# Bias set-up of a two-layer graph network: row sums on GpSimd, two matmuls per power in the cube steps, edge sort in the one-pass type

**Trace summary.** The page is one execution under the profiler, slowest core; times in us unless marked ns, Lnnn a source line. Parts: engine busy times, 40 slices in busy tenths (PEclk is TensorE's granted clock), DMA queues, the critical chain, the costliest instruction groups (busy, mean ns, idle before and its releaser), DMA issues.

```text
span 436.1 us, 5866 instructions
## 1 busy us (share of the span) xinstructions
PE 406.4 (93%) x2029; PEld 340.2 (78%) x2029; DVE 295.0 (68%) x840; ACT 146.8 (34%) x343; POOL 67.7 (16%) x72
## 2 busy tenths in 40 slices
PE   2899999999999899999999999999999999997655
PEld 2787876889868787888888888888888888895335
DVE  5979675677863794476447943774479446789884
ACT  2462322332123453333134533331245333412521
POOL 4000000001404021033050110330401003122000
PEclk9999999999999999999999999999999999999968
DMA  7800000000014000000260000002500000000202
GB/s 225 310 2 0 0 3 0 2 0 2 0 48 129 17 2 1 2 0 2 72 207 10 0 0 0 0 1 71 195 23 0 2 0 3 0 2 0 96 0 98
DMA packets 14055, 16.62 MB, mean 38 GB/s; under 512 B 1616, under 2 KB 9168, under 8 KB 14032
## 3 DMA queue, kind: packets, MB, share of 16 engines
q1 hardware_dynamic: 12288, 13.05, 9.0%
q0 software_dynamic: 1024, 3.15, 2.3%
q10 hardware_dynamic: 720, 0.13, 0.2%
HBM read 8.99 MB, written 7.34 MB: 37 GB/s over the span
## 4 chain that ended last, share of the span: by engine, by line
PE 78%; DVE 15%; ACT 2%; issue 1%; POOL 1%; DMA 1%; ACTq 0%; DVEq 0%; POOLq 0%
PE bank L408 23%; PE bank L410 22%; PE bank L409 22%; PE bank L634 2%; DVE B L1081 2%; PE bank L546 2%; DVE stats L1195 1%; DMA lr<-in_d 1%; DVE lr L1084 1%; DVE X L1081 1%; PE bank L428 1%; PE bank L481 1%; POOL rows L381 1%; PE bank L676 1%; PE bank L675 1%
## 5 line engine op out<-in xcount | busy, mean ns | idle before, releaser
L1081 DVE TENSOR_TENSOR X<-bank,X 128x128 f32<-128x128 f32 (+4 forms) x104 | 41.5, 401 | 53.7 <-ACT B2h L798 34.4
L408 PE MATMUL bank<-Zh,Vh 128*128 128x384 f32 x192 | 66.6, 347 | 2.5 <-DVE B2l L1081 2.5
L409 PE MATMUL bank<-Zl,Vh 128*128 128x384 f32 x192 | 64.9, 338 | 0.0
L410 PE MATMUL bank<-Zh,Vl 128*128 128x384 f32 x192 | 64.9, 338 | 0.0
L408 PE MATMUL bank<-MT_hi,x0h 128*128 128x512 f32 x128 | 52.3, 409 | 0.0
L410 PE MATMUL bank<-MT_hi,x0l 128*128 128x512 f32 x128 | 50.7, 396 | 0.0
L409 PE MATMUL bank<-MT_lo,x0h 128*128 128x512 f32 x128 | 50.5, 394 | 0.0
L814 ACT ACTIVATE Vh<-bank 128x512 fp32r<-128x512 f32 x48 | 28.2, 594 | 59.7 <-PE bank L410 47.2
L408 PEld LDWEIGHTS bank<-Zh,Vh 128*128 128x128 f32 x192 | 36.0, 188 | 7.0 <-DVE B2l L1081 5.0
L798 ACT ACTIVATE B<-bank 128x128 f32<-128x128 f32 x64 | 17.6, 275 | 65.9 <-PE bank L410 65.9
L1081 DVE TENSOR_TENSOR Vl<-bank,Vh 128x512 fp32r<-128x512 f32 x32 | 22.0, 686 | 25.5 <-ACT Vh L814 25.5
(11 more groups left out here) (286 smaller groups left out, 820.8 us busy)
## 6 DMA issues: line engine op xcount, KB each, us to landing
X<-in_x SPq DMA_DIRECT2D x4, 1024.0 KB, 8.2
x_rows<-X SPq DMA_DIRECT2D x12, 256.0 KB, 2.4
out<-X SPq DMA_DIRECT2D x3, 1024.0 KB, 4.8
A<-in_adj SPq DMA_DIRECT2D x2, 512.0 KB, 4.8
out<-X SPq DMA_DIRECT2D x1, 512.0 KB, 3.6
out<-X SPq DMA_DIRECT2D x2, 256.0 KB, 3.1
rows<-x_rows,gidx POOLq DMA_INDIRECT x12, 4.2
irow<-in_src SPq DMA_DIRECT2D x1, 128.0 KB, 10.2
```

The lines of the kernel that those rows point to most:

```text
L408: pe.matmul(o, ah, bh, start=start, stop=False)
L409: pe.matmul(o, ah, bl, start=False, stop=False)
L410: return pe.matmul(o, al, bh, start=False, stop=stop)
L1081: return dve.tensor_tensor(o, x_, y_, op)
```

**Old kernel.**

- median of 3 runs: 439.2 us (438.24 to 439.4)
- the profiled execution's own time: 438.04 us
- its span in the trace: 436.1 us
- mean granted TensorE clock: 0.986
- PE, weight loads: 406.4 us (93%), 340.2 us (78%)
- DVE, ACT, POOL: 295.0 us (68%), 146.8 us (34%), 67.7 us (16%)
- chain that ended last: PE 78%, DVE 15%, ACT 2%

**Computes.**

```python
def _L0_gnn_ref(x, adj_mx, alpha_train, w, d, fc_in_w, fc_in_b, vt):
    h = jnp.einsum('bnd,ed->bne', x, fc_in_w) + fc_in_b
    ...
    def euler_step(h, _):
        ax = jnp.einsum('nm,bmd->bnd', adj_mx, h)
        f = alph * 0.5 * (ax - h) + h @ w_eff - h + x0
        return (h + dt * f, None)
    h, _ = jax.lax.scan(euler_step, h, None, length=N_STEPS)
    return h
def _L1_gnn_ref(H, W_lin, W_val, a, W_out, A0, src, dst):
    ...
    m = jax.ops.segment_max(e_t, src, num_segments=n)
    ex = jnp.exp(e_t - m[src])
    denom = jax.ops.segment_sum(ex, src, num_segments=n)
    attn = ex / denom[src]
    ...
h = jnp.maximum(_layernorm(x, axis=-1), 0.0)
x = x + _L0_gnn_ref(h, adj, ...)
h = jnp.maximum(_layernorm(x, axis=-1), 0.0)
x = x + _L1_gnn_ref(h, ..., adj, src, dst)
```

**Modification.** GpSimd adds the eight tiles (four of the high and four of the low part) of M into one 128x512 tile, then those of M²; ScalarE rounds each sum to float32r and GpSimd takes the remainder. `setup_bias_first` then has 5 matmuls. In the cube step the high and low parts of the four rows stand side by side in one stationary operand U, so that there are two matmuls per tile of M³; the two halves of the result are added where the rows are turned back, in `setup_bias_columns(1)`, by two float32 matmuls for one transpose, and in `setup_bias_sum`, through `crow`. The tiles of the edge sort (`perm`, `ecolb`, and a copy `colr` of `colf`) become float32r.

```diff
+            usplit = sb("usplit", [P, 4, N], F32R, sums_scope)
+            uacc = sb("uacc", [P, 2, N], F32, sums_scope)
...
-            Uh = sb("Uh", [P, NT, Q * BLOCKS], F32R, middle_scope)
-            Ul = sb("Ul", [P, NT, Q * BLOCKS], F32R, middle_scope)
+            U = sb("U", [P, NT, Q * BLOCKS], F32R, middle_scope)
...
-            ecolb = sb("ecolb", [P, 2, ET, P], F32, middle_scope)
-            perm = sb("perm", [P, ET, E], F32, middle_scope)
+            ecolb = sb("ecolb", [P, 2, ET, P], F32R, middle_scope)
+            perm = sb("perm", [P, ET, E], F32R, middle_scope)
...
         @block.gpsimd
...
+            for j, (mh, ml) in enumerate(((M1h, M1l), (M2h, M2l))):
+                acc = uacc[:, j, :]
+                pool.wait_ge(S.mt_lo, (j + 1) * NT)
+                pool.tensor_tensor(acc, mh[:, 0, :].bitcast(F32), ml[:, 0, :].bitcast(F32), ALU.add).then_inc(S.u_acc, 1)
+                for t in range(1, NT):
+                    for i, m in enumerate((mh, ml)):
+                        pool.wait_ge(S.u_acc, j * (2 * NT - 1) + 2 * t - 1 + i)
+                        pool.tensor_tensor(acc, acc, m[:, t, :].bitcast(F32), ALU.add).then_inc(S.u_acc, 1)
+            for j in range(2):
+                pool.wait_ge(S.u_hi, j + 1)
+                pool.tensor_tensor(usplit[:, 2 * j + 1, :], uacc[:, j, :], usplit[:, 2 * j, :].bitcast(F32), ALU.subtract).then_inc(S.u_lo, 1)
...
         @block.tensor
             def setup_bias_first():
                 pe.wait_ge(S.mt_lo, 2 * NT)
-                n = 0
-                for j, parts in enumerate(([onesr[:, :]], [M1h, M1l], [M2h, M2l])):
-                    for m in parts:
-                        for t in range(NT if j else 1):
-                            rhs = m[:, t, :] if j else onesr[:, :]
-                            mm = pe.matmul(PL[0][0:4, :], rowsel[:, j, :], rhs, start=(n == 0), stop=(n == 4 * NT))
-                            n += 1
+                pe.wait_ge(S.u_lo, 2)
+                pe.matmul(PL[0][0:4, :], rowsel[:, 0, :], onesr[:, :], start=True, stop=False)
+                for k in range(4):
+                    mm = pe.matmul(PL[0][0:4, :], rowsel[:, 1 + k // 2, :], usplit[:, k, :], start=False, stop=(k == 3))
...
             def setup_bias_columns(i):
-                rows = slice(Q * i, Q * i + 4)
+                rows = slice(Q * i, Q * i + (8 if i else 4))
                 for t in range(NT):
-                    mm = pe.transpose(PL[1][:, 4 * t:4 * t + 4], urow[rows, part(t)], ident[rows, rows])
+                    o = PL[1][:, 4 * t:4 * t + 4]
+                    if i == 0:
+                        mm = pe.transpose(o, urow[rows, part(t)], ident[rows, rows])
+                    else:
+                        pe.matmul(o, urow[rows, part(t)], ident[rows, Q * i:Q * i + 4], start=True, stop=False)
+                        mm = pe.matmul(o, urow[rows, part(t)], ident[rows, Q * i + 4:Q * i + 8], start=False, stop=True)
...
             def setup_bias_cube(i):
                 for m in range(NT):
-                    mm = product(PL[0][0:Q * i + 4, :], Uh[:, m, 0:Q * i + 4], Ul[:, m, 0:Q * i + 4],
-                                 M3h[:, m, :], M3l[:, m, :], m == 0, m == NT - 1)
+                    pe.matmul(PL[0][0:Q * i + 8, :], U[:, m, 0:Q * i + 8], M3h[:, m, :], start=(m == 0), stop=False)
+                    mm = pe.matmul(PL[0][0:Q * i + 8, :], U[:, m, 0:Q * i + 8], M3l[:, m, :], start=False, stop=(m == NT - 1))
...
             def setup_edges():
-                        mm = pe.matmul(PL[1][:, 2 * r:2 * r + 2], perm[:, t, part(r)], colf[:, t, :], start=(t == 0), stop=(t == ET - 1))
+                        mm = pe.matmul(PL[1][:, 2 * r:2 * r + 2], perm[:, t, part(r)], colr[:, t, :], start=(t == 0), stop=(t == ET - 1))
...
         @block.scalar
+            def setup_sums_hi(j):
+                act.wait_ge(S.u_acc, (j + 1) * (2 * NT - 1))
+                copy(usplit[:, 2 * j, :], uacc[:, j, :]).then_inc(S.u_hi, 1)
...
                 square_copy(3, NT - 1)
+                setup_sums_hi(0)
                 for t in range(NT):
                     blocks(0, 0, t, t + 1)
+                setup_sums_hi(1)
                 setup_bias_rows(0)
```

More of the change, by code:

```diff
@@ L74, in gnn_two_layers @@
         TB = sb("TB", [P, NT, D])
+        with ExitStack() as sums_scope:
+            usplit = sb("usplit", [P, 4, N], F32R, sums_scope)
+            uacc = sb("uacc", [P, 2, N], F32, sums_scope)
         gat = sb("gat", [P, NT, 2 * E], F32R)
@@ L153, in gnn_two_layers @@
         gidx = sb("gidx", [P, 2 * ET], U32)
+        colr = sb("colr", [P, ET, 2], F32R)
         x1_rows = nc.dram_tensor("x1_rows", (N, W), F32, kind="Internal").ap()
@@ L175, in gnn_two_layers @@
             m_lo_first m_lo_rest mt_mm mt_hi mt_lo z_step r_mm r_sb st_mm st_sb zt_done zt_mm zk_hi zk_lo
-            x1_stored ln1_step ln1_var ln1_std ln1_done w_mm3 w_hi w_lo id_done tb_step tb_mm u_sb tb_hi tb_lo tb_out
+            x1_stored ln1_step ln1_var ln1_std ln1_done w_mm3 w_hi w_lo id_done tb_step tb_mm u_sb tb_hi tb_lo tb_out u_acc u_hi u_lo
             tb_added ed_step ed_mm ed_sb ed_flat ed_pick ed_picked ed_log ed_done lg_mm x0_c x0_t x0_hi
@@ L962, in setup_bias_columns @@
                 act.wait_ge(S.tb_mm, 3 + 2 * i)
-                copy(Uh[:, :, Q * (i + 1):Q * (i + 1) + 4], PL[1][:, 0:4 * NT].rearrange("p (t j) -> p t j", t=NT)).then_inc(S.tb_hi, 1)
+                copy(U[:, :, Q * (i + 1):Q * (i + 1) + 4], PL[1][:, 0:4 * NT].rearrange("p (t j) -> p t j", t=NT)).then_inc(S.tb_hi, 1)
             def setup_bias_sum():
@@ L1441, in setup_ccols @@
                     n = Q * (k // POW) + k % POW
-                    mm = ts(ccols[:, n:n + 1], stack[:, STEPS - k, 2 * D:2 * D + 1], float(comb(STEPS, k)), None, ALU.mult)
+                    for c in (n, n + 4) if k >= POW else (n,):
+                        mm = ts(ccols[:, c:c + 1], stack[:, STEPS - k, 2 * D:2 * D + 1], float(comb(STEPS, k)), None, ALU.mult)
                 mm.then_inc(S.tb_step, 1)
@@ L1453, in setup_ones @@
                 dve.memset(urow[:, :], 0.0)
-                dve.memset(Uh[:, :, :].bitcast(F32), 0.0)
-                dve.memset(Ul[:, :, :].bitcast(F32), 0.0)
+                dve.memset(U[:, :, :].bitcast(F32), 0.0)
                 dve.memset(rowsel[:, :, :].bitcast(F32), 0.0).then_inc(S.tb_step, 1)
@@ L1465, in setup_bias_low @@
                 dve.wait_ge(S.tb_hi, i + 1)
-                cols = slice(Q * (i + 1), Q * (i + 1) + 4)
-                low(Ul[:, :, cols], PL[1][:, 0:4 * NT].rearrange("p (t j) -> p t j", t=NT), Uh[:, :, cols]).then_inc(S.tb_lo, 1)
+                n = Q * (i + 1)
+                low(U[:, :, n + 4:n + 8], PL[1][:, 0:4 * NT].rearrange("p (t j) -> p t j", t=NT), U[:, :, n:n + 4]).then_inc(S.tb_lo, 1)
             def setup_edges_rank(step):
@@ L1485, in setup_edges_rank @@
                     for t in range(ET):
-                        mm = dve.tensor_reduce(rank[:, t:t + 1], perm[:, t, :], AX_X, ALU.add)
+                        mm = dve.tensor_reduce(rank[:, t:t + 1], perm[:, t, :].bitcast(F32), AX_X, ALU.add)
                     mm.then_inc(S.ed_step, 1)
@@ L1494, in setup_edges_rank @@
                             mm = ts(ecolb[:, s, t, :], ident[:, :], 0.0, colf[:, t, s:s + 1], ALU.mult, ALU.add)
+                    mm = dve.tensor_copy(colr[:, :, :], colf)
                     mm.then_inc(S.ed_step, 1)
```

**Outcome.** The kernel now needs 2.8% more time.

The kernel after took 451.48 us (median of 4 runs, 450.67 to 452.57) where the kernel before took 439.27 us (median of 4, 438.24 to 439.4): a ratio of 1.0285, with a 95% interval of 1.0258 to 1.0312. The profiled execution has a span of 449.6 us where it was 436.1 us, and a mean granted TensorE clock of 0.966 where it was 0.986.

What follows compares the result with a forecast made beforehand. The prediction took TensorE to bound the stretch from 62 to 102 us, its matmuls following almost without gap. Its terms, +0.2 - 1.8 + 1.2 - 1.6 = -2.0 us, gave 437.2 us, between 435.6 and 439.4.

Steps and rivals of the forecast that it cites:

- the sums themselves: Ahead of the first bias step: GpSimd's fourteen adds, about 1.7 us each, should be done long before 63 us.
- the strongest way to slower: GpSimd's adds slow VectorE, and the 2.9 us wait grows or TensorE's clock falls: 3 to 4 us, 440.7 us; slower 0.08.
- first bias step, with the wait for the low part: From 62.63 us: twelve of 17 matmuls go, but TensorE waits for the low part of M²'s sum; +0.2 us.
- its wait of TensorE: In the first bias step: TensorE idles some 2.9 us for ScalarE's rounding and GpSimd's subtraction, to about 65.5 us.
- two cube steps: Each cube step loses four matmuls that start 0.23 us apart: twice 0.92, -1.8 us.
- second turn back: Four one-record transposes become eight float32 matmuls: 1.6 us where about 0.3 stood, +1.2 us.
- edge sort on TensorE: Half the records and, in the first part, fewer passes: 0.5 and 0.4 us instead of 1.72 and 0.81, -1.6 us.

**Why the prediction was wrong.**

The main cause of the slowdown is that GpSimd's fourteen adds of 128x512 tiles held up VectorE while TensorE depended on it. Put alone into the kernel before, with nobody using the sums, they took it from 439.57 to 454.98 us. The rest of the change without them measured 438.86 us, which is not distinguishable from the kernel before.

**The step that failed.** The prediction asked of the adds only whether they would be done before the sums are needed, at 63 us ("the sums themselves, fourteen adds at about 1.7 us, should be done long before 63 us"). They were: the last ended at about 47 us, in a kernel in which the sums were needed at 76. But its sum had no term for what they cost through VectorE. What they do to VectorE meanwhile was named as the strongest way to slower, at 3 to 4 us together with the clock and with a chance of 8%. It was 13.7 us by the time TensorE reached the first blocks. In three places VectorE instructions that read only SBUF were held up beside the adds, and TensorE ran into their delay:

- Two of the tiny steps of the layer norm (128x16 elements) went from 0.17 to 1.13 and from 0.18 to 1.22 us, and two scalings of 16x512 ahead of them in VectorE's queue from 0.84 to 2.24 us together. ScalarE waited 4.2 us for their result, with the copy of the small stack behind it in its queue, and TensorE waited 3.7 us for that copy.
- Nine scalings of 128x128 tiles went from 1.4 to 6.2 us together. The low part `Vl`, which stands behind them in VectorE's queue, came late and TensorE waited 2.9 us for it.
- Eight multiply-adds of 128x128 went from 1.70 to 3.38 us together; TensorE waited 3.2 us for the next `Vl`.

**What made 10 us of waits into 14.** Behind the first wait and the last, TensorE's granted clock was 0.50 for 4.9 and 4.0 us, 1.2 instead of 2.4 GHz, after stretches in which it had been busy for 0.2 of 3.9 and 0.75 of 6.9 us. That added 2.5 and 1.9 us. In the profiled execution another 1.7 us came on top at the end of the kernel: from the first scatter of the last part on it took 46.3 us at a mean clock of 0.81, where the kernel before took 44.6 at 0.87. What lowered the clock there isn't shown; with the adds alone the same stretch took 46.3 us too, and on 16 partitions 48.1, while the other three kernels stayed between 44.7 and 45.2.

**Why the page before hid it.** TensorE showed no idle time at all from 20 to 55 us, so nothing there looked as if it hung on another engine. But VectorE was busy for 8.8 of 10 us from 30 to 40, and its low parts stand between TensorE's steps there. The prediction looked at 62 us, where the result of the adds is used, and not at 17 to 47 us, where they run. A trace of the kernel before even had the effect in it. While GpSimd added the bias tiles from 109.2 to 114.4 us, VectorE's four comparisons of 128x256 took 874 ns each, and two of 128x512, a little later and without GpSimd beside them, 478 ns each:

```profile
L1084 DVE TENSOR_SCALAR gat<-nrow,nodecol 128x256 fp32r<-128x256 f32 x4 | 3.3, 874 | 0.0
...
L1084 DVE TENSOR_SCALAR scat<-lrt,lr 128x512 fp32r<-128x512 f32 x2 | 0.9, 478 | 0.0
```

**Lock or bandwidth.** With the fourteen adds alone put into the kernel before, but on 16 of the 128 partitions, an eighth of the data at 1.3 us each, it took 454.48 us, and the eight scalings took the same 4.95 us. So the amount over all partitions doesn't matter. A contest for bandwidth within each partition would look the same in that run; against it speaks that a step of 128x16 elements took six to seven times as long as without the adds (1.13 us for 0.17), close to the whole length of an add. The Trainium skill, page "SBUF — State Buffer", section "Who interferes with whom", states that VectorE's second pair of SBUF ports is GpSimd's only one, and that it is taken for a whole instruction; it is used by VectorE's instructions with two SBUF inputs and by `tensor_scalar` in a mode with two ports, and not by those with at most one SBUF input outside that mode. The traces agree as to which instructions are held: among the two-input and scaling instructions single ones took up to 1.35 us, the length of an add, while the one that reads PSUM and `Vh` stayed at 0.68 us and the statistics of the input at 1.62 us for eight. How the two engines take turns is open: other instructions of the same kinds kept their length beside the adds.

**Place, not amount.** The same fourteen adds started at 58.7 us cost 0.9 us (440.45 for 439.57). They held up VectorE's steps of 128x16 elements there too, to 1.25 us, but TensorE had only one new wait of 1.6 us. The seven adds over M alone, started at 17 us, cost 4.7 us (444.23), by the first of the three waits only and the clock behind it.

**What was right.** The steps that were reckoned came out close:

| step | predicted | measured |
|---|---|---|
| first bias step, with the wait for the low part | +0.2 | -0.1 |
| its wait of TensorE | 2.9 | 2.5 |
| two cube steps | -1.8 | -1.8 |
| second turn back | +1.2 | +1.5 |
| edge sort on TensorE | -1.6 | -1.7 |

The wait for the low part really was as long as twelve matmuls were worth, so the sums on GpSimd would have won next to nothing even with no one held up. Behind the first bias step the sum was missed by little: with a wait of TensorE for VectorE behind the edge sort (0.7 us, which the prediction did not have) the part from the cube steps to the first cube product won 1.35 us where 2.2 were expected, in the kernel without the sums and in the kernel after alike. That this gain reaches the end was taken for granted, and the times don't settle it. Without the sums the kernel wasn't distinguishable from the one before; yet the kernel after took 451.48 us where the kernel before with the adds alone took 454.98, and 1.5 us of that lie in the shorter steps. In the profiled execution without the sums it was lost again, as GpSimd's gather of stored rows waited for their stores to land and TensorE then waited 2.5 us in the blocks of group 1.

**What to carry to other kernels.**

Work given to GpSimd is not free because GpSimd is idle: look at what VectorE runs in the time in which it would run, count its instructions that read SBUF only, take each as able to last as long as one GpSimd instruction (up to 1.35 us beside adds of 1.3 here), and ask who waits for it and what stands behind it in its queue. An engine that shows no idle time may still hang on another by a hair; read the slack where the new work runs, not only where its result is used. And ask of each new wait of TensorE what the clock does behind it: here the three waits, 9.8 us together, brought another 4.4 us at the lower clock, while a wait of 2.5 us at 76 us brought none and one of the same length in the run without the sums was followed by a clock of 0.67 for 4 us.

**What the runs showed of the hardware.**

- A GpSimd add of 512 elements per partition took 1.3 us on 128 partitions and the same on 16, and both held up VectorE alike. VectorE instructions of 128x16 elements, 0.17 us when alone, took up to 1.25 us beside it. The section of the Trainium skill named above has this as a lock and not a share of bandwidth; the length of the held 128x16 steps bears it out, and the run on 16 partitions fits it.
- A float32 matmul of only four columns with an 8-row stationary operand cost 0.22 us (two records, from one pair's start to the next), nearly as much as a 512-column matmul in the one-pass type at 0.23 us; a transpose with a 4-row operand had cost 0.08 us.
- The one-pass type took the 128x256 matmuls of the edge sort from 0.43 to 0.12 us each, more than a factor of two.
